# First attention layer of a graph-attention kernel: a finished chunk is divided and split one step later, and the next source row is loaded behind the third chunk's inverses

## The chip, the cores and the metric

The kernel runs on one core of a Trainium2 chip. The metric is the device time of one execution in microseconds (us). The core's engines run side by side and wait for each other by semaphores: PE multiplies matrices, DVE and ACT do elementwise work, POOL too, and SP issues the transfers of this stage.

## The reference

The whole program is a graph attention network of two layers followed by a mixture of experts, on 1250 nodes with 768 features. The change lies in the first attention layer, which has 8 heads of 128 channels:

```python
h = (x @ W.T).reshape(n, heads, out_ch)
a_src = jnp.einsum('nhc,hc->nh', h, att_src)
a_dst = jnp.einsum('nhc,hc->nh', h, att_dst)
e = jax.nn.leaky_relu(a_src[src] + a_dst[dst], NEG_SLOPE)
m = jax.ops.segment_max(e, dst, num_segments=n)
ex = jnp.exp(e - m[dst])
denom = jax.ops.segment_sum(ex, dst, num_segments=n)
alpha = ex / (denom[dst] + EPS)
out = jax.ops.segment_sum(alpha[:, :, None] * h[src], dst, num_segments=n)
...
h = jax.nn.relu(out.reshape(n, heads * out_ch) + bias)
```

## The kernel before

Edges are counted earlier in the program, and the logarithm of the count of each pair of nodes is kept as a dense matrix (`ln_c`). The layer (`attend_heads`) can so work on dense rows: a step takes one head and 128 destination nodes against all 1250 source nodes. There are 8 heads of 10 steps, 80 steps, and 10 more rounds of the loop in which the last products are finished. Each engine has its own written program with the same step counter `k`, and only semaphores tie them together.

In step `k` POOL adds the head's source row, held as a broadcast on all partitions in `s_row`, to `ln_c` (L1005). ACT makes the leaky part (L1015). DVE adds both and takes the maximum (L1067). ACT takes the exponential and the row's sum, the denominator (L1039). PE transposes the ten 128x128 tiles (L1133). In the next step DVE copies two thirds of them out of PSUM (L1076) and ACT the rest (L1043).

The head's output is made in three chunks of destinations, of 4, 3 and 3 steps (`DST_CHUNKS`). When a chunk's steps are over, PE multiplies it with `h` in portions that `PRODUCTS` spreads by hand over the steps that follow (L1154). Counted in steps from the head's start, chunk 0 is finished in step 7, chunk 1 in step 10 and chunk 2 in step 13. Two PSUM buffers take turns, `op[:, g % 2]`, so a chunk `g` may start only when chunk `g - 2` has been split (`h1_lo`).

The sums stand along partitions, but the division needs them along the free dimension. So the factors, which DVE's reciprocal makes one step after the chunk's last step (L1084), make a round trip: SP writes them to DRAM element by element (L981), waits until they have landed, and loads them back as a broadcast (L987). The function is `turn_inverse`. Two `inv` buffers take turns. The very last chunk takes another way, through PE (L1116, L1141) and a copy by ACT (L1053).

A finished chunk is divided and gets bias and ReLU in place (`divide`, L1094 and L1096 on DVE), ACT copies its high fp16 half (`high`, L1028), and DVE subtracts that to get the low half (`low`, L1102). These are called at the end of a step's work: `divide` and `high` two steps after the chunk was finished, `low` three steps after.

SP's program also loads the source row of the head after next (`load_s`, L974), 640 KB as a broadcast, when POOL and ACT have read the old one in that buffer.

Of the kernel before, what the change touches and what calls it, by code (L numbers as in the profile page):

```python
# [909 lines left out]
def attend_heads(nc, mem, sem, const, ln_c, h, h1, nad, s_row, in_s, bias_col, in_bias, a_rows, inv_rows):  # L910
# [18 lines left out]
    CHUNK = len(DST_CHUNKS)  # L929
    LAST = HEADS * CHUNK - 1  # L930
# [11 lines left out]
    def chunk_tiles(g):  # L942
        head, c = divmod(g, CHUNK)
        return head, DST_CHUNKS[c][0], DST_CHUNKS[c][1]
# [10 lines left out]
    done_at = {}  # L955
# [5 lines left out]
    with (  # L961
# [6 lines left out]
        @block.sync  # L968
        def _(eng):
            def load_s(head):  # L970
                eng.wait_ge(in_s, 16 * head)
                eng.wait_ge(relu_ready, (head - 1) * NT)
                eng.wait_ge(base_ready, (head - 1) * NT)
                eng.dma_start(s_row[:, head % 2, :].rearrange("p (t n) -> p t n", t=NT),  # L974
                              a_rows[head * NT:(head + 1) * NT, :].unsqueeze(0).to_broadcast([P, NT, P]))\
                    .then_inc(in_s, 16)

            def turn_inverse(g):
                head, a, n = chunk_tiles(g)
                eng.wait_ge(factor_ready, g + 1)  # L980
                eng.dma_start(inv_rows[g, 0:n * P].rearrange("(t p) -> p t", p=P),  # L981
                              factor[:, head * NT + a:head * NT + a + n],
                              allow_slow_non_contiguous=True).then_inc(inv_kept, 16)
                eng.wait_ge(inv_kept, 16 * (g + 1))
                if g >= 2:
                    eng.wait_ge(divided, g - 1)
                eng.dma_start(inv[:, g % 2, 0:n * P],  # L987
                              inv_rows[g:g + 1, 0:n * P].to_broadcast([P, n * P])).then_inc(in_inv, 16)

            for head in range(HEADS):  # L990
                for c in range(CHUNK):
                    if c == CHUNK - 1 and head + 2 < HEADS:
                        load_s(head + 2)
                    if head * CHUNK + c < LAST:
                        turn_inverse(head * CHUNK + c)

        @block.gpsimd
        def _(eng):
# [9 lines left out]
        @block.scalar  # L1008
        def _(eng):
            def relu(k):  # L1010
                head = k // NT
                eng.wait_ge(in_s, 16 * (head + 1))
                if k >= 1:
                    eng.wait_ge(q_ready, k)
                eng.activation(rp[:, 0:N], s_row[:, head % 2, 0:N], ACT.Relu, bias=nad[:, k:k + 1],  # L1015
                               scale=-0.8).then_inc(relu_ready, 1)

            def add_tiny(g):
                head, a, n = chunk_tiles(g)
                at = slice(head * NT + a, head * NT + a + n)  # L1020
                eng.wait_ge(p_ready, head * NT + a + n)
                eng.activation(scaled[:, at], den[:, at], ACT.Copy, bias=TINY, scale=1.0 / S_ACT)\
                   .then_inc(scaled_ready, 1)

            def high(g):
                head, a, n = chunk_tiles(g)
                eng.wait_ge(bent, g + 1)
                eng.activation(h1[:, head, 0, a * P:(a + n) * P], op[:, g % 2, 0:n * P], ACT.Copy)\  # L1028
                   .then_inc(h1_hi, 1)

            eng.wait_ge(in_bias, 16)
            eng.activation(bias_act[:, :], bias_col[:, :], ACT.Copy, scale=S_ACT).then_inc(bias_ready, 1)
            relu(0)
            for k in range(STEPS + NT):
                if k + 1 < STEPS:
                    relu(k + 1)
                if k < STEPS:
                    eng.wait_ge(neg_ready, k + 1)
                    eng.activation(q[:, k % RING, 0:N], q[:, k % RING, 0:N], ACT.Exp,  # L1039
                                   bias=neg_top[:, k:k + 1], accum_out=den[:, k:k + 1]).then_inc(p_ready, 1)  # L1040
                if 1 <= k <= STEPS:
                    eng.wait_ge(p_turned, 3 * k)
                    eng.activation(pt[:, (k - 1) % NT, 2 * BANK // P:NT, :].rearrange("p t n -> p (t n)"),  # L1043
                                   tp[:, 2 * BANK:NP], ACT.Copy).then_inc(read_top, 1)
                if k in chunk_ends:
                    add_tiny(chunk_ends[k])
                if k == STEPS:

                    n = chunk_tiles(LAST)[2]  # L1050
                    eng.wait_ge(inv_turned, 1)
                    eng.wait_ge(divided, LAST - 1)
                    eng.activation(inv[:, LAST % 2, 0:n * P], tp[:, 0:n * P], ACT.Copy).then_inc(inv_read, 1)  # L1053
                if k - 2 in done_at:
                    high(done_at[k - 2])

        @block.vector
        def _(eng):
            eng.wait_ge(pads, 1)
            eng.wait_ge(bias_ready, 1)  # L1060

            def logits(k):
                eng.wait_ge(relu_ready, k + 1)
                eng.wait_ge(base_ready, k + 1)
                if k >= RING:
                    eng.wait_ge(p_turned, 3 * (k - RING + 1))
                eng.tensor_tensor_reduce(q[:, k % RING, 0:N], rp[:, 0:N], base[:, k % 2, 0:N], 1.0, -MASK / 2,  # L1067
                                         ALU.add, ALU.max, top[:, k:k + 1]).then_inc(q_ready, 1)
                eng.wait_ge(q_ready, k + 1)
                eng.tensor_scalar(neg_top[:, k:k + 1], top[:, k:k + 1], -1.0, None, ALU.mult)\  # L1070
                   .then_inc(neg_ready, 1)

            def read_turned(k):
                for b, read in enumerate((read_low, read_mid)):
                    eng.wait_ge(p_turned, 3 * k + b + 1)
                    eng.tensor_copy(pt[:, k % NT, b * (BANK // P):(b + 1) * (BANK // P), :]  # L1076
                                    .rearrange("p t n -> p (t n)"),
                                    tp[:, b * BANK:(b + 1) * BANK]).then_inc(read, 1)

            def inverse(g):  # L1080
                head, a, n = chunk_tiles(g)
                at = slice(head * NT + a, head * NT + a + n)
                eng.wait_ge(scaled_ready, g + 1)
                eng.reciprocal(factor[:, at], scaled[:, at]).then_inc(factor_ready, 1)  # L1084

            def divide(g):
                head, a, n = chunk_tiles(g)
                eng.wait_ge(out_done, g + 1)
                if g < LAST:
                    eng.wait_ge(in_inv, 16 * (g + 1))  # L1090
                else:
                    eng.wait_ge(inv_read, 1)
                place = op[:, g % 2, 0:n * P]
                eng.tensor_tensor(place, place, inv[:, g % 2, 0:n * P], ALU.mult).then_inc(divided, 1)  # L1094
                eng.wait_ge(divided, g + 1)
                eng.tensor_scalar(place, place, bias_act[:, head:head + 1], 0.0, ALU.add, ALU.max)\  # L1096
                   .then_inc(bent, 1)

            def low(g):
                head, a, n = chunk_tiles(g)  # L1100
                eng.wait_ge(h1_hi, g + 1)
                eng.tensor_tensor(h1[:, head, 1, a * P:(a + n) * P], op[:, g % 2, 0:n * P],  # L1102
                                  h1[:, head, 0, a * P:(a + n) * P], ALU.subtract).then_inc(h1_lo, 1)

            for k in range(STEPS + NT):
                if k < STEPS:
                    logits(k)
                if 1 <= k <= STEPS:
                    read_turned(k - 1)
                if k - 1 in chunk_ends:  # L1110
                    inverse(chunk_ends[k - 1])
                if k == STEPS:
                    head, a, n = chunk_tiles(LAST)
                    eng.wait_ge(factor_ready, LAST + 1)
                    for i in range(n):
                        eng.tensor_scalar(spread[:, i * P:(i + 1) * P], const["ident"][:, :],  # L1116
                                          factor[:, head * NT + a + i:head * NT + a + i + 1], None, ALU.mult)\
                           .then_inc(spread_ready, 1)
                if k - 2 in done_at:
                    divide(done_at[k - 2])  # L1120
                if k - 3 in done_at:
                    low(done_at[k - 3])

        @block.tensor
        def _(eng):
# [1100 lines left out]
```

## Time and profile before

| | |
|---|---|
| Median of 3 runs | 1722.39 us (1720.36 to 1726.76) |
| The profiled execution's own time | 1732.97 us |
| Its span, first to last instruction | 1731.2 us |
| Share of the span: PE, DVE, ACT, POOL | 90%, 64%, 49%, 16% |
| Mean granted TensorE clock in it | 0.97 |
| First attention layer within the span | 311.05 to 641.41 us |

The profile is of one execution. It lists each engine's instructions with their start and length, and, where an engine stood idle, what ended the wait. Times below count from the start of the span. A busy share over the whole program mixes stages with different limits, so a stage is read by itself.

### The profile page before, as it was taken

How to read it: one execution, taken by the hardware profiler on the slowest of the kernel's cores; microseconds unless marked ns; L12 is line 12 of the kernel's file. 1: busy time of each engine (PE TensorE's matmuls, PEld its weight loads, DVE VectorE, ACT ScalarE, POOL GpSimd, SP SyncE). 2: the span in 40 equal slices, each digit the busy share in tenths (PEclk: the TensorE clock that was granted, in tenths of full speed). 3: DMA queues.
4: the chain of work that ended last, by engine and by line, in shares of the span. 5: the costliest groups of instructions: out<-in, count | busy, mean ns of one | idle time of the engine just before them, and what ended most of it. 6: DMA issues, size and time to landing. Idle time of an engine off the chain costs nothing. (4 is left out here: it accounts for less than half of the span.)

```text
span 1731.2 us, 24928 instructions
## 1 busy us (share of the span) xinstructions
PE 1559.1 (90%) x8615; PEld 882.4 (51%) x8615; DVE 1102.7 (64%) x1810; ACT 846.3 (49%) x1322; POOL 272.0 (16%) x120
## 2 busy tenths in 40 slices
PE   6986665579989889999999899999999998999999
PEld 3442322456556545555554455555555554555555
DVE  7989998779879756553332366666666667766200
ACT  3169999778878736531111333333333335666100
POOL 0000000767768715200000000000000000000000
PEclk9998899699999989999999999999999998999999
DMA  4001100022322226551210444444444436873311
GB/s 178 19 28 37 33 19 10 7 31 32 48 34 31 20 58 162 97 164 55 55 46 19 115 118 117 117 117 117 117 117 117 117 114 196 238 208 99 78 55 52
DMA packets 204683, 146.91 MB, mean 85 GB/s; under 512 B 171758, under 2 KB 173768, under 8 KB 204464
## 3 DMA queue, kind: packets, MB, share of 16 engines
q1 hardware_dynamic: 204592, 145.75, 33.2%
q8 instruction: 51, 0.84, 0.2%
q14 instruction: 40, 0.33, 0.1%
HBM read 78.70 MB, written 28.35 MB: 62 GB/s over the span
## 5 line engine op out<-in xcount | busy, mean ns | idle before, releaser
L1005 POOL TENSOR_TENSOR base<-s_row,ln_c 128x1250 f32<-128x1250 f32 x80 | 227.4, 2844 | 80.4 <-DVE top L1067 79.6
L102 PE MATMUL di_l<-x2t_hi,ph_hi 128*128 128x512 f16 (+1 forms) x576 | 196.1, 340 | 5.0 <-PEq L1226 3.6
L103 PE MATMUL di_l<-x2t_lo,ph_hi 128*128 128x512 f16 (+1 forms) x576 | 196.1, 340 | 0.0
L104 PE MATMUL di_l<-x2t_hi,ph_lo 128*128 128x512 f16 (+1 forms) x576 | 196.0, 340 | 0.0
L1154 PE MATMUL at_o<-pt,h 128*128 128x384 f32 (+1 forms) x480 | 189.7, 533 | 0.0
L900 PE MATMUL fs<-one_src,one_dst 128*128 128x512 f16 x720 | 116.9, 316 | 66.9 <-ACT one_dst L811 56.8
L1133 PE MATMUL at_t<-ident,q 128*128 128x128 f32 x800 | 111.2, 290 | 54.0 <-ACT q L1039 53.1
L1133 PEld LDWEIGHTS at_t<-ident,q 128*128 128x128 f32 x800 | 95.5, 148 | 98.3 <-ACT q L1039 86.9
L646 DVE TENSOR_SCALAR one_src<-iota,src,worth 128x625 f16<-128x625 f16 x360 | 131.8, 440 | 4.1 <-PE fs L900 3.1
L1015 ACT ACTIVATE at_r<-s_row,nad 128x1250 f32<-128x1250 f32 x80 | 104.5, 1307 | 43.5 <-DVE top L1067 42.7
L900 PEld LDWEIGHTS fs<-one_src,one_dst 128*128 128x128 f16 x720 | 55.1, 103 | 128.3 <-ACT one_dst L811 74.8
L1076 DVE COPY pt<-at_t 128x512 f32<-128x512 f32 x160 | 103.5, 685 | 26.0 <-PE at_t L1133 25.0
L1067 DVE CUSTOM_DVE_ANT_0 q<-at_r,base 128x1250 f32<-128x1250 f32 x80 | 115.8, 1448 | 5.6 <-POOL base L1005 3.6
L1154 PEld LDWEIGHTS at_o<-pt,h 128*128 128x128 f32 x480 | 87.5, 195 | 56.6 <-issue 26.1
L2056 PE MATMUL co_c<-hid_hi,ps_hi 128*128 128x385 f16 x320 | 105.7, 330 | 8.8 <-DVE ps_lo L1990 8.8
L1039 ACT ACTIVATE q<-q,neg_top 128x1250 f32<-128x1250 f32 x80 | 105.8, 1323 | 1.9 <-DVE neg_top L1070 1.8
L102 PE MATMUL di_h<-xw,pt_hi 128*128 (+1 forms) x320 | 104.3, 326 | 1.8 <-DVE pt_lo L1725 1.8
L1767 DVE TENSOR_REDUCE top<-lg 128x1 f32<-128x1250 f32 x32 | 46.6, 1455 | 92.2 <-ACT lg L1701 92.2
L2060 PE MATMUL co_c<-hid_hi,ps_lo 128*128 128x385 f16 x320 | 105.1, 329 | 0.0
L2058 PE MATMUL co_c<-hid_lo,ps_hi 128*128 128x384 f16 x320 | 104.7, 327 | 0.0
L806 ACT ACTIVATE apart<-iota,minus_dst 128x128 f16<-128x128 f16 x330 | 102.1, 386 | 5.1 <-PE fs L900 2.5
L104 PE MATMUL di_h<-xw,pt_lo 128*128 (+1 forms) x320 | 104.3, 326 | 0.0
(276 smaller groups left out, 3142.0 us busy)
## 6 DMA issues: line engine op xcount, KB each, us to landing
logits_t<-lg SPq DMA_DIRECT2D x32, 625.0 KB, 3.3
phf<-in_phi SPq DMA_DIRECT2D x32, 384.0 KB, 3.6
logits_in<-logits_t SPq DMA_DIRECT2D x16, 640.0 KB, 5.4
logits_in<-logits_t SPq DMA_DIRECT2D x16, 610.0 KB, 5.4
w2f<-in_w2t SPq DMA_DIRECT2D x16, 384.0 KB, 3.6
s_row<-a_rows SPq DMA_DIRECT2D x9, 640.0 KB, 6.5
ew1f<-in_fw SPq DMA_DIRECT2D x6, 768.0 KB, 5.3
wf<-in_fw SPq DMA_DIRECT2D x12, 384.0 KB, 6.0
```

The source lines that it names most:

```text
L102: eng.matmul(out, lh, rh, start=first, stop=False, skip_group_check=True)
L103: eng.matmul(out, lh, rl, start=False, stop=False, skip_group_check=True)
L104: return eng.matmul(out, ll, rh, start=False, stop=last, skip_group_check=True)
L646: eng.tensor_scalar(one_src[:, place(b, i), 0:HALF], const["iota"][:, 0:HALF], src[:, ds(col, 1)], worth[:, ds(col, 1)], ALU.is_equal, ALU ...
L900: mm = eng.matmul(counts(g)[:, a:a + n], one_dst[:, place(b, i), :], one_src[:, place(b, i), a:a + n], start=False, stop=b == PIECES - 1 a ...
L1005: eng.tensor_tensor(base[:, k % 2, 0:N], s_row[:, head % 2, 0:N], ln_c[:, j, 0:N], ALU.add)\
L1039: eng.activation(q[:, k % RING, 0:N], q[:, k % RING, 0:N], ACT.Exp, bias=neg_top[:, k:k + 1], accum_out=den[:, k:k + 1]).then_inc(p_ready, 1)
L1067: eng.tensor_tensor_reduce(q[:, k % RING, 0:N], rp[:, 0:N], base[:, k % 2, 0:N], 1.0, -MASK / 2, ALU.add, ALU.max, top[:, k:k + 1]).then_i ...
L1133: mm = eng.transpose(tp[:, t * P:(t + 1) * P], q[:, k % RING, t * P:(t + 1) * P], const["ident"][:, :])
L1154: mm = eng.matmul(op[:, g % 2, 0:n * P], h[:, head, t, :], pt[:, a:a + n, t, :], start=t == 0, stop=t == NT - 1, skip_group_check=True)
L2056: eng.matmul(cp[:, bank, 0:HID + 1], high, hid[0][:, slot, 0:HID + 1], start=begin, stop=False, skip_group_check=True)
L2060: mm = eng.matmul(cp[:, bank, 0:HID + 1], low, hid[0][:, slot, 0:HID + 1], start=False, stop=end, skip_group_check=True)
```

## The change

`divide` (DVE) and `high` (ACT) are called three steps after a chunk was finished instead of two, and `low` four steps after instead of three. In SP's program `turn_inverse` of the head's third chunk comes ahead of `load_s` instead of behind it.

```diff
             for head in range(HEADS):
                 for c in range(CHUNK):
+                    if head * CHUNK + c < LAST:
+                        turn_inverse(head * CHUNK + c)
                     if c == CHUNK - 1 and head + 2 < HEADS:
                         load_s(head + 2)
-                    if head * CHUNK + c < LAST:
-                        turn_inverse(head * CHUNK + c)
...
-                if k - 2 in done_at:
-                    high(done_at[k - 2])
+                if k - 3 in done_at:
+                    high(done_at[k - 3])
...
-                if k - 2 in done_at:
-                    divide(done_at[k - 2])
                 if k - 3 in done_at:
-                    low(done_at[k - 3])
+                    divide(done_at[k - 3])
+                if k - 4 in done_at:
+                    low(done_at[k - 4])
```

## Rows read from the trace of the kernel before

**Rows 1.** Busy time of the engines in the first attention layer: start:end, length, engines.

```profile
311.05:641.41 330.36, 283.20 (x1286) 181.51 (x1286) 267.63 (x499) 248.99 (x369) 224.37 (x79) 0.94 0.23 28
```

**Rows 2.** The same by head, between divisions of first chunks; last all seven.

```profile
core 0: us, PE busy (x) PEld busy (x) DVE busy (x) ACT busy (x) POOL busy (x), PEclk, DMA share, GB/s
347.27:392.00 44.73, 35.49 (x162) 22.70 (x161) 33.30 (x64) 31.01 (x48) 28.44 (x11) 0.92 0.24 30
392.00:427.25 35.25, 33.71 (x162) 21.36 (x161) 33.10 (x63) 30.91 (x48) 28.44 (x11) 1.00 0.25 39
...
347.27:623.35 276.08, 243.46 (x1122) 154.32 (x1121) 232.67 (x436) 217.01 (x323) 195.06 (x69) 0.96 0.27 32
```

**Rows 3.** Waits of DVE and of SP, 340 to 625: total us, times, longest.

```profile
DVE at_o L1094 <- DMA inv<-inv_rows: 21.2, 7, 7.6
DVE pt L1076 <- PE at_t L1133: 18.4, 28, 2.6
...
SPq L981 <- DVE factor L1084: 19.9, 11, 5.4
```

**Rows 4.** Issue to landing of lines L981 (x23), L987 (x23), L974 (x6), in order.

```profile
DMA to landing us min/median/max: 8.7/11.1/13.2
...
DMA to landing us min/median/max: 3.0/5.3/11.1
...
DMA to landing us min/median/max: 6.3/6.9/13.3
```

**Rows 5.** SP's issues around heads 5 and 6: start, length, transfer.

```profile
547.99 0.37 SPq L974 DMA_DIRECT2D s_row<-a_rows  x1
548.41 0.42 SPq L981 DMA_DIRECT2D inv_rows<-factor  x1
...
586.93 3.02 SPq L981 DMA_DIRECT2D inv_rows<-factor  x1
```

**Rows 6.** DVE's instructions of the chunks, heads 1 and 2.

```profile
396.15 0.17 DVE L1084 RECIPROCAL factor<-scaled 128x3 f32<-128x3 f32 x1
...
410.27 0.17 DVE L1084 RECIPROCAL factor<-scaled 128x4 f32<-128x4 f32 x1
...
417.37 0.55 DVE L1102 TENSOR_TENSOR h<-at_o,h 128x384 f16<-128x384 f32 x1
...
420.78 0.17 DVE L1084 RECIPROCAL factor<-scaled 128x3 f32<-128x3 f32 x1
...
427.25 0.69 DVE L1094 TENSOR_TENSOR at_o<-at_o,inv 128x512 f32<-128x512 f32 x1
...
431.40 0.17 DVE L1084 RECIPROCAL factor<-scaled 128x3 f32<-128x3 f32 x1
```

**Rows 7.** PE's transposes after a long wait and one step later.

```profile
612.45 2.39 PE L1133 MATMUL at_t<-ident,q 128*128 128x128 f32 x10 [4.14 <-ACT q L1039]
...
618.69 1.25 PE L1133 MATMUL at_t<-ident,q 128*128 128x128 f32 x10
```

**Rows 8.** DVE's copies in step 11 of head 5, PE's third chunk.

```profile
548.47 1.28 DVE L1076 COPY pt<-at_t 128x512 f32<-128x512 f32 x2
...
552.32 2.10 PE L1154 MATMUL at_o<-pt,h 128*128 128x384 f32 x6
```

**Rows 9.** Landings of the first row load (351.77) and the write behind it (352.17).

```profile
DMA to landing us min/median/max: 13.3/13.3/13.3
...
DMA to landing us min/median/max: 13.0/13.0/13.0
```

**Rows 10.** POOL's sums at the start of head 3.

```profile
422.44 2.85 POOL L1005 TENSOR_TENSOR base<-s_row,ln_c 128x1250 f32<-128x1250 f32 x1 [0.16 <-DVE top L1067]
426.05 2.84 POOL L1005 TENSOR_TENSOR base<-s_row,ln_c 128x1250 f32<-128x1250 f32 x1 [0.76 <-DVE top L1067]
```

**Rows 11.** The end of the stage, in order of time.

```profile
624.87 0.60 ACT L1028 ACTIVATE h<-at_o 128x512 f16<-128x512 f32 x1 [0.86 <-DVE at_o L1096]
...
627.17 0.69 DVE L1102 TENSOR_TENSOR h<-at_o,h 128x512 f16<-128x512 f32 x1
...
630.81 1.46 PE L1154 MATMUL at_o<-pt,h 128*128 128x384 f32 x4
...
631.01 0.49 ACT L1053 ACTIVATE inv<-at_t 128x384 f32<-128x384 f32 x1 [4.80 <-PE at_t L1141]
```

## The prediction

> **What bounds the kernel now.** I read the stretch of the first attention layer first. It lasts 330.36 us, and no engine fills it: DVE, the busiest but for PE, works 267.63 us, PE 283.20 [rows 1]. So the next view is the same stretch head by head, cut where DVE begins to divide the first chunk of a head. Seven such periods last 276.08 us, 39.4 each; DVE is busy for 33.1 to 33.3 us in any of them, yet one takes 35.25 us and another 44.73 [rows 2]. 35.25 is therefore what a head costs when nothing is late, and 276.08 - 7 x 35.25 = 29.3 us is what this change can reach in these periods. The waits name the lateness: DVE stood seven times, 21.2 us, in front of the division, waiting for the broadcast of the inverses; its 28 short waits for PE's transposes are 18.4 us [rows 3]. A long wait is paid again: after 4.14 us without work PE starts at a lower clock, and ten transposes that take 1.25 us take 2.39 [rows 7]. This is how 21.2 us of waits become 29.3.
>
> Why are inverses late? A round trip is a write of factors to DRAM (median 11.1 us to landing, 8.7 to 13.2), then a broadcast load back (median 5.3, 3.0 to 11.1) [rows 4]. SP waits for the write before it issues the load, and does nothing else meanwhile. In the busy part three round trips go from 548.41 to 586.93, 38.5 us for a head, 12.84 each [rows 5]: longer than the 35.25 that DVE needs. With the median landing and some 0.4 us of issue a turn would be 11.5, three 34.5. SP still found idle time waiting for factors (19.9 us [rows 3]), because each long wait of DVE lets SP catch up.
>
> **The change, part by part.** No instruction is added or removed; the work of DVE, ACT and PE is the same.
>
> *Divide one step later.* I number a head's steps 0 to 9 and go on to 17. In the undisturbed stretch the factors of the third chunk are ready at 396.15, of the next head's first chunk at 410.27, second 420.78, third 431.40. The first chunk is divided at 427.25, 17.0 us after its factors. Its new place is that of the old split, one step on: there DVE has just done the reciprocal of 431.40, so 21.2 us. For the third chunk the old split's place is 417.37, also 21.2 after 396.15 [rows 6]. So every inverse gets about 4 us more. It needs 0.2 to pick up, 12.4 to land back to back (12.84 less the issue), 5.3 to load: 17.9. SP may be 21.2 - 17.9 = 3.3 us behind before DVE waits.
>
> *What the new places hold.* Division (step 10) now follows a reciprocal, and the split (14, 17) shares a step with one; 0.17 us each, already in the sum of DVE. Steps 12, 15 and 18, and 19 behind it, are left without such work, where DVE now runs ahead and meets the short waits for PE; before these were 11, 14 and 17 (but for a reciprocal) and 18. As many, so I take their cost as unchanged; all of one head's share, 18.4 / 7 = 2.6 us [rows 3], is the bound either way for their growing or vanishing.
>
> *Split one step later, and PE's buffer.* A chunk may start only when the split two chunks before is done. The tightest pair has the split of the first chunk in step 11, where the third chunk starts. In head 5 that step's copies begin at 548.47 and take 1.28, a split 0.66 to 0.69, so it would end near 550.4; the third chunk's first product is at 552.32 [rows 8]. 1.9 us spare: nothing. Without it each head would pay what is lacking.
>
> *The source-row load.* In heads 0 to 5 SP now issues it behind the third chunk's load instead of 0.4 us before that chunk's write [rows 5]. The write no longer has it in front, but the next first chunk's write has. I cost the exchange at zero for the three turns of a head. In the first head it matters: load (351.77, 13.3 us) and write (352.17, 13.0) landed together at 365.1 [rows 9], and the division stood 7.6 us, the longest wait [rows 3]. The next factors come 14.1 us after the third's [rows 6], so even there SP is free again.
>
> The load itself comes later. On the clock of rows 6 it would go at 396.15 + 0.2 + 12.4 + 0.4 = 409.2, or 416.0 if SP is 6.85 behind (below), and land 6.9 later, 13.3 at worst [rows 4]. Its first reader, POOL's sum, starts at 422.44 and, given the 426.05 at which the next could start, has some 3 us to spare [rows 10]. Hidden in the likely case (422.9), 3.5 late in the worst.
>
 By that rule a row load of 13.3 us would now hold up the first chunk's write by at most 0.5 us a head (13.3 - 12.4 - 0.4), 3 us in six heads, and the sum below would be 1714.7 instead of 1711.7.
>
> *How much waiting is left.* If SP is on time at head 1's first chunk, one turn of 11.5 leaves it 1.0 behind at the second (factors 10.5 apart), and 12.84 - 10.6 more, 3.2, at the third: just inside 3.3. With the row load's 0.4 it is 3.2 + 13.24 - 14.1 = 2.3 behind at head 2, then 4.6 and 6.85: DVE waits 1.3 and 2.25 there, 3.55 together. From then SP sets the pace: 38.5 - 35.25 = 3.25 in each of four further heads, 13.0. Left: 16.5 us of the 29.3, gain 12.8. These waits are each near 2 us, under the one that cost PE its clock.
>
> *The tail.* With no steps left, the order costs. The first chunk of the last head was divided before the last step, so ACT's half of the split ran at 624.87 (0.60 us) and DVE's at 627.17 (0.69), both well before PE started the last chunk at 630.81, which needs them. Now the division comes in that step behind the spread factors, and ACT's half comes after ACT's copy of the last inverses (631.01, 0.49), which waits for PE [rows 11]. 631.01 + 0.59 + 0.60 + 0.69 + some 0.1 puts PE at 633.0: 2.2 us late, with 6.6 us of products behind it. Nothing covers them. Bounds: 0, if the copy could pass, and 2.2.
>
> Sum: -12.8 + 2.2 = -10.6 us. The profiled execution took 1732.97 around its span of 1731.2, above the median by 10.6 and above all three runs; against its own time the sum is 1722.4. Part of its excess may be this stage's, so I take the difference and not the ratio of excess: 1722.39 - 10.6, 1711.7.
>
> **The rivals.**
> *The queue keeps up.* If turns cost the median (11.5), SP needs 34.5 + 0.4 a head, under 35.25; all 29.3 go, less the tail's 2.2: 1695.3, or 1705.9 if the profile's extra 10.6 were this stage's waits. For: SP's 19.9 us of idling and the median. Against: back to back, turns were 12.84, and removing waits makes them so.
>
> *The change doesn't do what it says.* If SP is always full, 4 us of grace are spent once and the waits return at the new step: gain 4 - 2.2, 1720.6; with an unlucky extra landing of 10 or 11 us in place of 5.3, no gain. For: the 38.5 us rate, almost the mean of 39.4. Against: two heads were undisturbed, and the first long wait stood behind the row load.
>
> *Slower: the source row late.* POOL and ACT, then DVE, wait for the row. At the worst landing with SP 6.85 behind it is 3.5 late. Waits of 21.2 us cost 29.3 in the profile, the lower clock included, so 3.5 would cost some 4.8, six times 29: 1711.7 + 29 = 1740.7. It decides (slower by over 0.5%) from (10.6 + 8.6) / 6 = 3.2 us a load. For: the load moves by over 14 us, toward its reader. Against: median landing 6.9.
>
> **How the numbers follow.** One measurement can tell about 0.5%, 8.6 us: 1713.8 to 1731.0 is no change. The queue takes back part (1705 to 1717): 0.50, forecast 1711.7. Keeps up (1695 to 1706): 0.22. No gain (1717 to 1724): 0.20. Source row late: 0.08. Three quarters of the first and all of the second are faster: 0.59. The rest of the first and the third: 0.33. Slower 0.08. The range 1699 to 1722 leaves out a third of the second case, a quarter of the third and the fourth, about 0.2.
>
> **What would show it.** Waits of the division for the inverses well under 21.2 us, none of 7.6 in head 1; periods of 35 us in the first heads and toward 38 later; SP's three turns back to back with hardly any wait for factors; PE's last chunk some 2 us further behind the last inverses' copy, with one idle stretch there. If periods stay at 35.3 to the end, the 12.84 was mis-sized. If POOL or ACT wait for the row, the third rival holds. If PE waits for the split in the middle of the stage, my 1.9 us was wrong.

## The result, and the profile after

The changed kernel takes 1717.96 us (median of 12 runs, 1711.79 to 1721.50), the kernel before in the same series 1722.18 (1716.11 to 1726.76). The ratio is 0.9973, with a 95% interval of 0.9962 to 0.9985: 4.2 us faster, a gain that more runs tell from nothing, but under the 0.5% that I had taken as the limit and well under half of the 10.6 us that I forecast. The prediction was wrong in size, though the measured time lies inside its range.

The profiled execution of the changed kernel took 1718.77 us around a span of 1717.0, close to its median. Its span is 14.2 us shorter than the one of before, while the medians differ by 4.2. That discrepancy is the first thing to explain, and it lies with the execution of before: 1732.97 us against a median of 1722.

The first attention layer by head, cut as in [rows 2] (four of the seven periods, then all seven together):

```profile
core 0: us, PE busy (x) PEld busy (x) DVE busy (x) ACT busy (x) POOL busy (x), PEclk, DMA share, GB/s
350.62:386.16 35.54, 33.52 (x161) 21.44 (x161) 33.24 (x64) 30.77 (x47) 28.22 (x11) 1.00 0.31 38
386.16:421.71 35.55, 33.52 (x161) 21.45 (x161) 33.25 (x65) 31.00 (x47) 28.49 (x11) 1.00 0.30 38
457.25:495.97 38.72, 36.41 (x177) 23.49 (x177) 33.41 (x64) 32.37 (x49) 29.84 (x11) 1.00 0.30 35
568.22:609.14 40.92, 35.70 (x163) 22.49 (x163) 32.48 (x64) 28.73 (x45) 21.28 (x8) 0.96 0.26 17
350.62:609.14 258.52, 238.07 (x1123) 152.54 (x1123) 232.19 (x436) 214.57 (x321) 191.95 (x68) 0.99 0.30 34
```

Seven periods last 258.52 us instead of 276.08, 17.6 less; my sum had 12.8. An undisturbed head takes 35.54 instead of 35.25, 0.29 more. Two periods are long, and the waits name them. Waits of DVE and SP in the same stretch as [rows 3], and of PE up to the end of the stage:

```profile
DVE pt L1076 <- PE at_t L1133: 17.5, 32, 1.7
DVE at_o L1094 <- DMA inv<-inv_rows: 6.2, 2, 3.4
...
SPq L981 <- DVE factor L1084: 7.3, 4, 2.2
...
PE at_o L1154 <- DVE h L1102: 1.9, 1, 1.9
```

DVE waited twice for inverses, 6.2 us, instead of seven times and 21.2; none is left in head 1. SP now hardly waits for factors (7.3 us, before 19.9): it is the full queue that I described. The pace can be read from the writes of the second chunks of heads 2 to 5 (start, length, transfer):

```profile
412.43 3.31 SPq L981 DMA_DIRECT2D inv_rows<-factor  x1
...
449.43 0.43 SPq L981 DMA_DIRECT2D inv_rows<-factor  x1
...
487.12 2.01 SPq L981 DMA_DIRECT2D inv_rows<-factor  x1
...
524.67 2.09 SPq L981 DMA_DIRECT2D inv_rows<-factor  x1
```

(524.67 - 412.43) / 3 = 37.4 us a head, slower than DVE's 35.54 but quicker than the 38.5 of [rows 5].

The end of the stage answers to [rows 11]. In order of time: PE's turning of the last inverses, ACT's copy, ACT's half of the split of the first chunk, DVE's half, PE's last chunk.

```profile
612.12 0.83 PE L1141 MATMUL at_t<-spread,ones 128*128 128x128 f32 x6
...
612.98 0.49 ACT L1053 ACTIVATE inv<-at_t 128x384 f32<-128x384 f32 x1 [4.80 <-PE at_t L1141]
613.37 0.59 ACT L1028 ACTIVATE h<-at_o 128x512 f16<-128x512 f32 x1
613.99 0.69 DVE L1102 TENSOR_TENSOR h<-at_o,h 128x512 f16<-128x512 f32 x1 [3.36 <-ACT h L1028]
...
614.83 6.69 PE L1154 MATMUL at_o<-pt,h 128*128 128x384 f32 x20 [1.89 <-DVE h L1102]
```

PE stands 1.89 us before the last chunk, by the very chain that I had drawn, at a price close to the 2.2 us of the sum. Something that the sum did not hold comes after it. The clock around the start of the second layer (4 us each; the last three numbers of a row are the granted clock, the DMA share and GB/s), first before, then after:

```profile
637.41:641.41 4.00, 0.01 (x1) 0.00 (x0) 1.75 (x3) 0.49 (x1) 0.00 (x0) 1.00 0.01 2
641.41:645.41 4.00, 3.96 (x13) 1.53 (x14) 0.14 (x1) 0.84 (x1) 0.11 (x1) 0.57 0.73 234
645.41:649.41 4.00, 4.00 (x25) 1.93 (x23) 2.98 (x4) 2.53 (x3) 0.00 (x0) 1.00 0.89 280
```

```profile
621.50:625.50 4.00, 0.02 (x1) 0.00 (x0) 1.75 (x3) 0.49 (x1) 0.00 (x0) 0.83 0.01 2
625.50:629.50 4.00, 3.95 (x12) 1.51 (x13) 0.00 (x0) 0.62 (x1) 0.11 (x1) 0.50 0.76 244
629.50:633.50 4.00, 4.00 (x20) 1.69 (x18) 3.32 (x4) 2.75 (x4) 0.00 (x0) 0.82 0.82 261
```

In both PE has 4 us without work between the layers. A mean clock between 0.50 (1.2 GHz) and 1.00 (2.4 GHz) is a mixture of the two levels. Before, 0.57 in the first 4 us of matmuls and 1.00 in the next 4 make some 3.4 us at 1.2 GHz; after, the clock had gone down earlier in the pause (0.83 there), and 0.50 and 0.82 make some 5.4 us. At half speed the 2.0 us more cost 1.0 us. And the whole second layer got longer. The first matmul of the expert part, which ends it:

```profile
L102 PE MATMUL di_l<-x2t_hi,ph_hi x576: 260/379/634, 959.4 to 1412.7; 128*128 128x512 f16 x192
```

```profile
L102 PE MATMUL di_l<-x2t_hi,ph_hi x576: 260/379/631, 945.4 to 1398.7; 128*128 128x512 f16 x192
```

From the end of the stage it is 318.0 us before (959.4 - 641.41) and 319.9 after (945.4 - 625.50): 1.9 us given back in code that the change does not touch. The other half of them lies near the end of the second layer, where PE waits 3.42 us for DVE in both. The two stretches of 4 us behind that wait, before and then after, differ again by some 1.0 us of full speed:

```profile
930.62:934.62 4.00, 4.00 (x12) 1.51 (x13) 0.72 (x1) 0.00 (x0) 0.00 (x0) 0.63 0.01 4
934.62:938.62 4.00, 4.00 (x19) 1.77 (x18) 0.00 (x0) 0.00 (x0) 0.00 (x0) 0.95 0.00 0
```

```profile
915.68:919.68 4.00, 4.00 (x10) 1.43 (x11) 0.72 (x1) 0.00 (x0) 0.00 (x0) 0.50 0.00 0
919.68:923.68 4.00, 4.00 (x16) 1.62 (x15) 0.00 (x0) 0.00 (x0) 0.00 (x0) 0.82 0.02 4
```

### The profile page after: what moved, and what is told of

Read it like the earlier page. It is cut to its first block and busy times, and to the rows that moved or that the text cites. A ratio compares the mean times of both kernels' runs of the same rounds, so it can differ in the third digit from the quotient of the medians.

```text
span 1717.0 us, 24928 instructions
## 1 busy us (share of the span) xinstructions
PE 1555.2 (91%) x8615; PEld 880.9 (51%) x8615; DVE 1103.0 (64%) x1810; ACT 846.2 (49%) x1322; POOL 272.3 (16%) x120
## 5 line engine op out<-in xcount | busy, mean ns | idle before, releaser
L102 PE MATMUL di_h<-xw,pt_hi 128*128 (+1 forms) x320 | 104.3, 326 | 1.8 <-DVE pt_lo L1725 1.8
L103 PE MATMUL di_h<-xw,pt_hi 128*128 (+1 forms) x320 | 104.3, 326 | 0.0
```

What stands on the lines that cost most here:

```text
L102: eng.matmul(out, lh, rh, start=first, stop=False, skip_group_check=True)
L103: eng.matmul(out, lh, rl, start=False, stop=False, skip_group_check=True)
```

## The experiments

The runs of a group share one chip and its runs of the kernel before. Those medians differ: 1722.18 (the series of the result), 1712.02 (first group), 1715.47 (second), 1724.62 (third), 1719.60 (fourth). So only ratios are compared across groups.

| Kernel | Median, us | Ratio to before (95%) |
|---|---|---|
| Group 1: row load moved alone | 1713.18 | 0.9998 (0.9979 to 1.0018) |
| division later alone | 1712.05 | 0.9988 (0.9970 to 1.0006) |
| old order, no round trip | 1705.21 | 0.9954 (0.9933 to 0.9975) |
| Group 2: changed kernel | 1712.93 | 0.9981 (0.9964 to 0.9999) |
| new order, no round trip | 1711.42 | 0.9970 (0.9954 to 0.9986) |
| changed kernel, end mended | 1708.64 | 0.9954 (0.9937 to 0.9971) |
| the same, writes issued ahead | 1711.09 | 0.9979 (0.9960 to 0.9997) |
| Group 3: old order, no round trip | 1704.54 | 0.9892 (0.9869 to 0.9916) |
| new order, no round trip | 1710.39 | 0.9924 (0.9899 to 0.9948) |
| new order, no trip, end mended | 1706.24 | 0.9900 (0.9875 to 0.9924) |
| only third chunks later | 1717.82 | 0.9973 (0.9956 to 0.9990) |
| Group 4: old order, rows written | 1706.30 | 0.9934 (0.9910 to 0.9958) |
| changed kernel, end mended | 1707.13 | 0.9934 (0.9911 to 0.9956) |
| new order, end mended, rows written | 1708.44 | 0.9945 (0.9924 to 0.9965) |

**The kernel before, profiled once more.** No edit.

> The kernel before once more, unchanged, for a second profile. Theory: the profile that I read had an unusual amount of waiting, and the median execution has some 10 us less. Then its own time lies near 1722, the first attention layer lasts near 320 us instead of 330.4, and the division waits 10 to 13 us for inverses instead of 21.2. Rival: a profiled execution of this kernel always waits that long and the timed ones do not. Then the time is again near 1733, the stage 329 to 331 us, the waits 20 to 22.

It took 1714.06 us, and its stage 312.1 (310.50 to 622.64), less than the 1722 and the 320 that the theory had. Waits of DVE for inverses and of SP for factors, and the landing of the 23 writes:

```profile
DVE at_o L1094 <- DMA inv<-inv_rows: 12.2, 4, 5.5
...
SPq L981 <- DVE factor L1084: 38.8, 19, 6.4
```

```profile
DMA to landing us min/median/max: 8.5/9.6/12.5
```

The waits are 12.2 us in place of 21.2, inside the 10 to 13 of the theory, but the chip also differs: the median write landed in 9.6 us, not in the 11.1 of [rows 4], and SP was idle for 38.8 us instead of 19.9. The execution that I read was one with much waiting, on a chip with late landings.

**What all waits are worth: the round trip left out, old order.**

```diff
-                    if head * CHUNK + c < LAST:
-                        turn_inverse(head * CHUNK + c)
...
-                if g < LAST:
-                    eng.wait_ge(in_inv, 16 * (g + 1))
-                else:
+                if g == LAST:
                     eng.wait_ge(inv_read, 1)
...
+            eng.memset(inv[:, :, :], 1.0).then_inc(pads, 1)
```

> The round trip of the inverses is left out: the tile of inverses holds ones, so the output is not divided but for the last chunk; everything else is the order of the kernel before. It shows what all waits for inverses are worth in timed runs. If the timed runs of before have the 29.3 us that I read out of its profile: 1693 to 1696. If the median execution has some 18: 1703 to 1706. If they have only some 10: 1711 to 1713.

1705.21 us on this chip, 6.8 under before; in the third group, on another chip, 1704.54, but there 20.1 under before (1724.62). Without the trip the program takes nearly the same on both chips. So what differs between these two is the waiting: 6.8 and 20.1 us, and by the same floor some 17.6 us in the series of the result (1722.18 - 1704.54). Nowhere is the median execution at the 29.3 that I took as given. The floor itself is a little high: POOL fills the tile with ones in 0.96 us ahead of the layer's first sum, and DVE begins some 0.9 us later for it.

**One part of the change at a time.**

```diff
+                    if head * CHUNK + c < LAST:
+                        turn_inverse(head * CHUNK + c)
                     if c == CHUNK - 1 and head + 2 < HEADS:
                         load_s(head + 2)
-                    if head * CHUNK + c < LAST:
-                        turn_inverse(head * CHUNK + c)
```

> Only the source-row load is moved behind the third chunk's inverses; division and split stay two and three steps after a chunk is finished. If the row load in front of the third chunk's write was what made inverses late, the waits of the division fall from 21.2 us to some 10 and the time to 1716 to 1719, near the changed kernel's. If the grace of 4 us is what counts and the load's place costs nothing, as my sum had it, the time stays at 1720 to 1723, and the waits move from one chunk to the other.

> Only division and split come one step later; the source-row load stays in front of the third chunk's write. If the grace counts: at most 8 us of waits in the profile and a time of 1717 to 1719, like the changed kernel. If the load's place counts: waits stay over 12 us and the time is 1720 to 1723.

Neither differs from before in time (0.9998 and 0.9988, both intervals hold 1), on a chip where only 6.8 us could be won. In the profiles the load alone left 6.5 us of waits, against 12.2 in the unchanged kernel, and the later division alone left none. So both do what they say to the waits, and the one that takes away most gains nothing that shows. That pointed to a price of the new order itself.

**The changed kernel on another chip.**

> The changed kernel once more, against the kernel before on this chip. If the gain is what the chip's write landings leave to be gained: where the median landing of the factors' write is near 9.5 us, as in the last four profiles' chip, the ratio lies within 0.25% of 1; where it is 11 or more, as in the first profiles, at 0.996 to 0.998. Rival: the gain belongs to the change alone and is 0.27% on any chip.

0.9981: the median landing here was 11.0 us, and the ratio is at the edge of the 0.996 to 0.998 expected for 11, but the interval (0.9964 to 0.9999) holds 0.9973 too, so the rival is not excluded. 3.3 us of waits were left in its profile.

**The price of the new order: the round trip left out of both.** The second kernel is the changed one with the edit shown above. Its first run, in group 2, had another partner; the pair in group 3 ran on one chip.

> The changed order with the round trip left out (the tile of inverses holds ones, the output is not divided but for the last chunk). It shows what the new order itself costs: by the profile after, 0.29 us more in each of seven heads and 1.9 us at the end, 3.9 us over the same kernel in the old order, so some 1709 where that one took 1705.2. Rival: the order is free, 1705 to 1706, and what is missing of the gain is waits.

> The old order without the round trip (the tile of inverses holds ones, the output is not divided but for the last chunk), beside the new order without it, now on one chip. If the order itself costs some 6 us, as the two profiles on different chips had it (spans 1703.4 and 1710.2), this one is 5 to 7 us under its partner. Rival: that was the chips' difference, and the order costs the 2.2 us of my sum.

> The new order without the round trip. If the order costs some 6 us: the stage ends 4 to 5 us later than in the old order without the trip, and the second layer takes 2 us more. If the order costs 2.2: 2 us later, and the second layer alike.

1711.42 alone in its group, where 1709 was expected, and then as a pair 1710.39 against 1704.54: the order costs 5.85 us where I had summed 2.2. In the profiles the stage lasts 3.8 us longer (311.82 to 618.00 against 311.90 to 614.28) and the second layer 2.1. The fill with ones is in both and cancels.

**The end mended.** In the step after the last, ACT's half of the split comes ahead of the copy that waits for PE.

```diff
+                if k - 3 in done_at:
+                    high(done_at[k - 3])
                 if k == STEPS:
                     n = chunk_tiles(LAST)[2]
                     eng.wait_ge(inv_turned, 1)
                     eng.wait_ge(divided, LAST - 1)
                     eng.activation(inv[:, LAST % 2, 0:n * P], tp[:, 0:n * P], ACT.Copy).then_inc(inv_read, 1)
-                if k - 3 in done_at:
-                    high(done_at[k - 3])
```

> The new order without the round trip and with ACT's half of the split ahead of its copy of the last inverses. If the tail is the larger part of the order's cost: 3 to 4.5 us under the new order without the trip. Rival: only the 1.9 us of PE's wait come back, and the rest is the short waits of every head and the second layer.

Without the trip, 1706.24: this one exchange gives back 4.15 of the 5.85 us, more than PE's wait of 1.9. In the profiles the stage is 2.5 us shorter than with the end unmended, and the second layer 2.0. Around the end of the stage, 4 us each: the old order, the new one, the new one mended, all without the trip.

```profile
610.28:614.28 4.00, 0.00 (x0) 0.03 (x1) 1.75 (x3) 0.49 (x1) 0.04 (x1) 0.96 0.00 0
614.28:618.28 4.00, 4.00 (x15) 1.55 (x16) 0.00 (x0) 0.84 (x1) 0.07 (x1) 0.61 0.75 247
618.28:622.28 4.00, 4.00 (x24) 1.91 (x23) 3.52 (x4) 2.61 (x4) 0.00 (x0) 1.00 0.86 283
```

```profile
614.00:618.00 4.00, 0.00 (x0) 0.03 (x1) 1.75 (x3) 0.49 (x1) 0.04 (x1) 0.78 0.00 0
618.00:622.00 4.00, 4.00 (x12) 1.49 (x13) 0.00 (x0) 0.84 (x1) 0.07 (x1) 0.50 0.75 240
622.00:626.00 4.00, 4.00 (x21) 1.77 (x20) 3.51 (x4) 2.78 (x4) 0.00 (x0) 0.87 0.79 270
```

```profile
611.04:615.04 4.00, 0.00 (x0) 0.03 (x1) 1.75 (x3) 0.49 (x1) 0.04 (x1) 0.97 0.00 0
615.04:619.04 4.00, 4.00 (x14) 1.56 (x15) 0.27 (x1) 0.84 (x1) 0.07 (x1) 0.61 0.75 246
619.04:623.04 4.00, 4.00 (x24) 1.93 (x23) 2.61 (x4) 2.53 (x3) 0.00 (x0) 1.00 0.80 267
```

Where PE stood before the last chunk, the clock fell sooner in the pause between the layers and came back later; with the wait gone, clock and second layer (317.5 us to the expert part, as in the old order's 317.4, against 319.5) are as before. What is left over the old order is 1.7 us, though the runs of the two overlap; the 0.29 us of short waits in seven heads are 2.0.

That PE's wait is what moves the clock is not shown by this. In the seventeen profiles the second layer lasts either 317.4 to 318.0 us or 319.0 to 320.2. All five in which PE waits for the split have the long one, but so have four in which it does not: the old order with rows written (320.2), only third chunks later (319.3), writes issued ahead (319.0) and the mended end in group 2 (319.5). The old order with rows written, around the end of its stage:

```profile
609.14:613.14 4.00, 0.00 (x0) 0.03 (x1) 1.71 (x3) 0.49 (x1) 0.04 (x1) 0.88 0.01 2
613.14:617.14 4.00, 4.00 (x12) 1.48 (x13) 0.00 (x0) 0.83 (x1) 0.07 (x1) 0.50 0.74 239
617.14:621.14 4.00, 4.00 (x19) 1.65 (x18) 2.82 (x3) 2.52 (x4) 0.00 (x0) 0.77 0.86 263
```

Here too the clock fell early in the pause and came back late, with no wait of PE ahead of the last chunk.

> The changed kernel, but in the step after the last one ACT makes its half of the split ahead of its copy of the last inverses. By my account of the tail it ends 1.9 us earlier than the changed kernel and PE no longer waits for the split. Rival: the copy, now later, holds the last division up and nothing is gained.

> The changed kernel with ACT's half of the split ahead of its copy of the last inverses, on another chip. If the end costs the changed kernel 4 us on any chip, its ratio to before is 0.25% under the changed kernel's (0.9973 and 0.9981): 0.995 to 0.9955. Rival: it was chance, 0.997 to 0.998.

In the complete kernel the mended end is 4.3 us under the changed one in group 2 (1708.64 against 1712.93), and 0.9954 and 0.9934 of before on two chips, the second below the 0.995 to 0.9955 expected. No wait of PE for the split is left. In group 2's profile the second layer still took 319.5 us (in group 4's 317.6), so in the first of them the clock did not follow; the gain in time did.

**Writes issued ahead.** SP writes the next chunk's factors before it waits for the last write, except at a head's end.

```diff
-                    if head * CHUNK + c < LAST:
-                        turn_inverse(head * CHUNK + c)
-                    if c == CHUNK - 1 and head + 2 < HEADS:
-                        load_s(head + 2)
+                    g = head * CHUNK + c
+                    if g < LAST:
+                        write_factors(g)
+                    if c >= 1:
+                        load_inverse(g - 1)
+                    if c == CHUNK - 1:
+                        if g < LAST:
+                            load_inverse(g)
+                        if head + 2 < HEADS:
+                            load_s(head + 2)
```

> As the kernel with the mended end, but SP issues the next chunk's write before it waits for the landing of the last one, except from a head's third chunk to the next head's first, where it waits. If SP's serial turns are what makes inverses late, the waits for inverses go to at most 3 us in the profile and the time to 1706 to 1709 with little spread. If single slow landings of a load (10 us and more) cause what is left, waits of 3 us or more remain and the time is that of the kernel with the mended end.

The waits fell to 2.5 us, from 4.3 in the kernel that it was built from, and yet the time is 2.5 us above that kernel's. So the waits came out as the first expectation had them, the time as neither. SP was never behind: it waited 205.1 us for factors, and the median write landed in 8.6 us. But first chunks' loads, which now stand behind the next write, took 8.2 us to land instead of 4.9 (issue to landing, x8):

```profile
inv<-inv_rows SPq DMA_DIRECT2D x8, 256.0 KB, 8.2
```

Why that costs time with so little waiting stays open; 1.4 us of the profile's 2.5 are there when the layer's first chunk is divided (352.25 us against 350.83), all but 0.2 of them lost within the layer.

**Only third chunks later.**

```diff
+    divide_at = {k + (3 if g % CHUNK == CHUNK - 1 and g < LAST else 2): g for k, g in done_at.items()}
...
-                if k - 2 in done_at:
-                    divide(done_at[k - 2])
-                if k - 3 in done_at:
-                    low(done_at[k - 3])
+                if k in divide_at:
+                    divide(divide_at[k])
+                if k - 1 in divide_at:
+                    low(divide_at[k - 1])
```

> Only third chunks but the last are divided and split a step later; the others stay at two and three steps, and the source-row load is behind the third chunk's inverses. If most waits are the third chunks' and the new order's cost lies in the first chunks' move: no wait of PE for the split, at most 6 us of waits for inverses, and a time 3 to 7 us under before. Rival: the first and second chunks wait instead, and the time is that of before.

6.8 us under before, inside the expected 3 to 7, and PE never waits for the split. But the waits are not at most 6:

```profile
DVE at_o L1095 <- DMA inv<-inv_rows: 14.3, 5, 4.6
```

On this chip the other chunks wait as the rival said. The end is spared, the waits are not, and the second layer is the long one all the same (319.3).

**The write itself.** PE turns the three or four columns of factors with the step's last transposes, ACT copies them out, and SP writes rows of 512 bytes.

```diff
-                eng.wait_ge(factor_ready, g + 1)
-                eng.dma_start(inv_rows[g, 0:n * P].rearrange("(t p) -> p t", p=P),
-                              factor[:, head * NT + a:head * NT + a + n],
-                              allow_slow_non_contiguous=True).then_inc(inv_kept, 16)
+                eng.wait_ge(f_kept, g + 1)
+                eng.dma_start(inv_rows[g, 0:n * P].rearrange("(t p) -> t p", p=P),
+                              turned[0:n, g % 2, :]).then_inc(inv_kept, 16)
...
+                        if b == 2 and k - 2 in chunk_ends:
...
+                            eng.transpose(tp[0:n, NP:NP + P], factor[:, head * NT + a:head * NT + a + n],
+                                          const["ident"][:, :])
```

> Old order of division, source-row load behind the third chunk's inverses; the factors are turned on PE and written to DRAM as rows of 512 bytes instead of element by element. If the write of single elements is what makes inverses late, its landing falls well under 8 us, the waits for inverses to 3 us or less, and the time to 1704.5 (no round trip at all) plus at most 3, on any chip. Rival: any write to DRAM lands that late, or the two steps that the turning takes eat the grace, and the time is that of before.

> The new order with the mended end, and the factors written as rows. If the rows take the waits away in the old order already, this one is not faster than that, and pays the short waits of the new order: 1 to 3 us more. Rival: the turned factors come two steps later, so the old order still waits, and the new one is faster.

SP issues the load 1.2 us after the write; in the kernel before, 9.2 to 13.2 us lay between the two:

```profile
338.28 0.31 SPq L983 DMA_DIRECT2D inv_rows<-turned  x1
339.46 0.34 SPq L988 DMA_DIRECT2D inv<-inv_rows  x1
```

No wait for inverses is left in the profile, in either order. The old order takes 1706.30 us, 13.3 under before on its chip and 1.8 above the kernel without any trip (group 3's); the new order with rows and mended end takes 1708.44, 2.1 more, as the short waits would have it, but the runs of the two overlap (1704.90 to 1708.59 and 1705.93 to 1708.72). With the element write gone, the change has nothing left to hide. The old order with rows takes 0.9934 of before, and so does the changed kernel with its end mended, on the same chip; the two cannot be told apart in time. The changed kernel as it is had 0.9973 and 0.9981, on other chips.

The row is what the Trainium skill would lead one to expect ("DMA: Bandwidth & Descriptors", Specifications: 512 bytes is the least transfer for full rate, below it the engine reads, modifies and writes); elements of 4 bytes landing in 8.6 to 11.6 us (medians) and rows passing in 1.2 agree with it. So does its rule to rearrange a transfer whose last dimension is not contiguous, as each element otherwise becomes a descriptor (same page, Rules for kernel authors). What share of the gain either rule has was not separated.

## Why the prediction missed

**The bound.** Right in its main part: what the stage takes beyond the engines' work comes from inverses that are late. Writing them as rows leaves no wait for them in the profile. That it is SP's waiting for each write, and not the slow write by itself, is less sure: with writes issued ahead the waits fell, but not the time. One reading was off: DVE is busy for 33.10 to 33.47 us in the seven periods, not for 33.3 at most; nothing hangs on it.

**What there is to win.** Mis-sized. I took 29.3 us from the one profiled execution, and corrected for its being 10.6 above the median only by keeping the difference. The floor without the trip puts the waiting of a median execution at some 17.6 us in the series of the result and at 6.8 on another chip.

**What is left of it.** I had 16.5 of 29.3 left and 12.8 won. By the floors of the pair, before has 17.6 us of waiting (1722.18 - 1704.54) and the changed kernel 7.6 (1717.96 - 1710.39): 10.1 won. The floors are from other chips, so this is worked out across chips; the old order's floor agreed on two of them within 0.7 us, the new order's within 1.0. In the profiled pair 17.6 us were won in the seven periods, more than I forecast, since SP's pace was 37.4 and not 38.5 us, and waits came in two periods instead of in all from head 2 on.

**What the new places hold.** Wrong: I put the growth of the short waits at nothing. It is 0.29 us a head, some 2.0 in all, inside the 2.6 that I had named as the bound, and nearly as large as the whole price in my sum.

**The tail.** The step that failed is the price of the order, which the sum put at the tail's 2.2 us and which is 5.85. The wait in the tail was placed and sized nearly right, 1.89 against 2.2 us. What stood at nothing was the short waits, some 2.0 us, and the second layer, 2.1 us longer in the pair's profiles, where PE's clock stays at 1.2 GHz for longer at its start; before and after differ so again near its end. Mending the end gives back 4.15 us without the trip and 4.3 with it, so most of the price hangs on the end. Why the clock comes back late stays open: it goes with PE's wait in all five profiles that have the wait, but four others show it without.

So 10.1 - 5.85 = 4.2 us stands in place of 12.8 - 2.2 = 10.6. That the first gives the measured gain is no further evidence, since the floors cancel in it. What was measured by itself is the 5.85, as a pair on one chip with six runs each.

**The source row and PE's buffer.** Hidden, as I said: in the profile after, POOL waits for no row, and in the middle of the stage PE never waits for the split. Other profiles show POOL waiting for a row for at most 1.9 us in all, among them the unchanged kernel's second one with 1.6. The swap of the load cost nothing that shows: the row loads landed in 6.3 to 11.7 us, each before the write behind it. The Trainium skill's rule on ordered completions (“DMA: Bandwidth & Descriptors”, Queues, rings and completion order) holds within one DMA engine, and is not the general order of completions that my sentence ahead of it names. Its price of up to 0.5 us a head needed a load of 13.3 us, and no load of the profile after took that long, so it was not put to the test.

**The rivals.** That the queue keeps up did not happen on the chip of the result (SP idle for 7.3 us); on group 1's chip the later division alone left no wait. The time, 1717.96 us, lies in the band that I gave to the rival that the change doesn't do what it says (1717 to 1724), and not in the forecast's own (1705 to 1717). But that rival's mechanism, waits that return at the new step, is not what the profile shows: 6.2 us are left of 21.2, and by the floors 5.85 of the 10.1 us won went into the order's price. That the range holds the time is therefore no merit of the sum. The late source row did not happen.

## What to carry to other kernels

A gain read out of waits needs the median execution's waits: compare the profiled execution's own time with the runs, and where it stands outside them, take the excess off the waits first. When work is put off by a step, follow it to the end of the loop, where there is no next step to hide it, and look at the order in which each engine's last instructions stand. Price it by a pair of kernels on one chip that differ in the order alone, not by the one wait that the profile shows. When a round trip is late, ask first why it is long: rows instead of elements took the cause away, where a later use only made room for it.

## What the runs showed of the hardware

- The same kernel's median went from 1712.0 to 1724.6 us over five series, while the program without the round trip took 1704.5 and 1705.2 on two chips. The median landing of a write of 384 or 512 single elements was 9.3 to 9.6 us in the three profiles of group 1's chip and 10.8 to 11.6 in the other series, but for 8.6 with writes issued ahead.
- After PE's 4 us without work between the layers, its matmuls ran at 1.2 GHz for some 3.4 us in the profile before and some 5.4 in the one after, and the whole second layer was 1.9 us longer. Half of these came at its start, half behind a second pause of 3.42 us near its end. Of seventeen profiles eight have a second layer of 317.4 to 318.0 us and nine one of 319.0 to 320.2; five of the nine follow a wait of PE of 1.9 us ahead of the last chunk, four follow none.
